# Expert sums of the first mixture layer moved from VectorE to TensorE, with a new order of steps

## The chip, the cores and the metric

The kernel runs on one core of a Trainium2 chip. The metric is the time of one execution on the device, in microseconds. A core has a TensorE (PE, matrix products), a VectorE (DVE), a ScalarE (ACT), a GpSimd (POOL) and DMA queues, of which SyncE (SP) issues most here. Each engine runs its own instructions in the order in which they stand, and semaphores tie the engines together.

## What is computed

Two layers, each a graph attention over 16 graphs of 512 nodes with 256 features, followed by a mixture of experts. The part that the change touches is the mixture of the first layer: four experts, of which each token takes two. Cut to what matters:

```python
    # first layer, experts; x is (16*512, 256) after a layer norm
    logits = x @ router_w + router_b
    topw, topi = jax.lax.top_k(logits, 2)
    topw = jax.nn.softmax(topw, axis=-1)
    mask = zeros((t, 4)).at[arange(t)[:, None], topi].set(topw)
    h = jax.nn.silu(jnp.einsum('td,edh->teh', xf, expert_w) + expert_b)
    comb = jnp.einsum('te,teh->th', mask, h)
    out = comb @ out_w + out_b
    y = xf + out          # then an RMS norm, and a residual
```

Around it stand, for every graph: layer norm, attention with a softmax over linked nodes (layer 0), the mixture above, layer norm, attention that keeps the 16 largest weights of a row (layer 1), layer norm, and the router of a second mixture of eight experts, whose rows are scattered to DRAM and worked off after the last graph.

## The kernel before

The work has two stages. In the first, the 16 graphs go through everything up to the second router; in the second, a loop over 72 tiles of 256 rows computes the eight experts. The change touches the first stage alone.

The first stage is a software pipeline written out by hand. It has 18 cycles. In cycle n an engine runs steps of graph n (written "0:"), of graph n-1 ("1:") and of graph n-2 ("2:"); the table `CYCLE` lists them for each engine, and the engine runs them in just that order. From cycle 2 to cycle 15 all three graphs are there, which makes 14 full cycles. A graph of 512 nodes is four tiles (t0 to t3) of 128 rows, and a half (h0, h1) is two of them. The three graphs in flight have buffers 0, 1 and 2; buffer 1 lies within a large tile called `late`, so the profile shows that name for many things of every third graph.

PSUM has eight banks. `BANK_NO` gives each matrix result a bank, and a PE step that writes a bank waits until the last result in that bank has been read.

The steps of which the prediction speaks:

- DVE `stats0` (mean and variance of the input), `elu0h0`, `elu0h1` (end of attention 0 and new statistics, L1075, L1080, L957), `stats1h0/h1` (L1005), `xn1h0/h1` (L1011, normalised rows for the experts), `xl1h0/h1` (L1087, low half of their float16 split), `sd0` (L1018 to L1030, five small instructions), `logits0` (L1091 and `gates`, L972 to L980), `top0` (`gates_end`, L986 to L994: the gate values), `g0` to `g3` (L1111 and L1113: for each tile one scaled copy and three multiply-adds, which sum the four gated experts), `max1h0/h1` and `kth0/kth1` (L1037, L1041, L1053: the 16 largest of a row), `keep1t0..t3` (L1062, L1064), and at the end `logits1`, `top1` and `slots` (L1167 writes where each row is to go).
- PE `xn1` (L708, transposes), `logits0` (L782), `row0` (L738), `z0` to `z3` (L790, L793: for each tile two groups of seven products with 512 columns, a bank each), `combh0/h1` (L708, transposes of the gated sum), `outh0/h1` (L806, L808), `p` (L763, transposes), `attn` (L773), `s` (L748, L749), `sd0` (L730), `wh` (L755), `logits1` (L816), `choice` (L825, L828).
- ACT `z0..z3` (L630, SiLU of a bank of 512 columns), `comb`, `xt` (L568), `exp` (L606, L607), `pt` (L611), `attn` (L616, L617), `link` (L574).
- POOL `stats0`, `stats1h0/h1` (L489, L491 and others: the reciprocal root of a variance), `split0/split1` (L501, L503, L507: each splits a block of the second mixture's weights into two float16 halves; 24 of them, two in each of cycles 0 to 11), and `send` (L535: eight indirect DMAs that scatter the rows of a graph; it waits for `slots`).

## Time and profile before

| | us |
|---|---|
| median of 3 runs | 1808.22 |
| lowest and highest | 1806.38, 1808.38 |
| the profiled execution | 1805.85 |
| its span | 1803.7 |
| TensorE busy in the span | 1610.8 |
| VectorE busy in the span | 1360.9 |

The profile is of one execution. "Busy" is the time in which at least one instruction of an engine runs. In a timeline, a start, a duration and the count of merged instructions are given, and in brackets how long the engine stood idle before and who ended that. A matrix product's duration includes its latency; how fast products follow one another is read from the starts. A float32 product with a general right side appears as two instructions in the trace and as one in the list of the program's order; a transpose appears as one in both. The second stage begins at about 1100 us.

### The profile page before, as it was taken

To read this page: it belongs to the slowest core of one execution; us is meant where nothing else is said; L and a number is where in the kernel's file an instruction comes from. 1 tells how busy PE (TensorE), PEld (TensorE's weight loads), DVE (VectorE), ACT (ScalarE), POOL (GpSimd) and SP (SyncE) were. 2 spreads that over 40 slices of the span, in tenths; PEclk is the share of its full clock that TensorE was granted. 3 is DMA by queue.
4 is the path that set the end of the run, shared out by engine and by line. 5 is a ranking of instruction groups with operands and counts; after the bars stand their busy time and mean duration, and the time that the engine had idled before them with its cause. 6 is when DMAs were issued, how large, how long until landed. Compare 5 with 4: busy or idle time off the path is not lost.

```text
span 1803.7 us, 37556 instructions
## 1 busy us (share of the span) xinstructions
PE 1610.8 (89%) x10749; PEld 1197.6 (66%) x10797; DVE 1360.9 (75%) x4269; ACT 1124.8 (62%) x2442; POOL 602.9 (33%) x645
## 2 busy tenths in 40 slices
PE   3789889988988988989999884599999999999997
PEld 2456565566656656656666553488888888888886
DVE  2588999899899899888988867366666666666665
ACT  1566666666666657667766543366666666666665
POOL 1223353354244344323312323133333333333333
PEclk9889889889988988989998886799999999999999
DMA  5211221231232122111200321343333333333333
GB/s 155 70 53 39 86 89 54 71 106 37 78 100 75 48 92 89 47 60 60 72 5 33 111 87 48 97 61 60 59 59 59 59 59 59 59 59 59 59 59 59
DMA packets 91937, 121.40 MB, mean 67 GB/s; under 512 B 9664, under 2 KB 70976, under 8 KB 91846
## 3 DMA queue, kind: packets, MB, share of 16 engines
q1 hardware_dynamic: 56262, 75.09, 13.8%
q0 software_dynamic: 27136, 36.81, 12.2%
q10 hardware_dynamic: 8448, 8.39, 1.4%
q8 instruction: 44, 0.72, 0.2%
q14 instruction: 47, 0.39, 0.1%
HBM read 66.62 MB, written 53.65 MB: 67 GB/s over the span
## 4 chain that ended last, share of the span: by engine, by line
PE 78%; DVE 14%; ACT 2%; issue 2%; DMA 2%; SPq 1%; POOL 1%; POOLq 0%; ACTq 0%; DVEq 0%
PE bank L861 20%; PE bank L773 12%; PE bank L879 11%; PE bank L793 10%; PE bank L808 4%; PE bank L763 3%; PE bank L755 3%; PE bank L708 3%; DVE top L1037 2%; PE bank L790 2%; DVE top L1053 2%; PE bank L837 2%; DVE xn L1041 2%; PE bank L876 2%; PE bank L816 2%
## 5 line engine op out<-in xcount | busy, mean ns | idle before, releaser
L861 PE MATMUL bank<-xt,f1h 128*128 128x256 f16 x2304 | 382.5, 273 | 1.6 <-DVE xt L1222 1.6
L551 POOL DMA_INDIRECT out<-whx,tsel x144 | 224.5, 1559 | 446.1 <-ACT whx L670 343.6
L861 PE MATMUL bank<-xt,late 128*128 128x256 f16 x1152 | 314.6, 273 | 0.0
L1235 DVE SCALAR_TENSOR_TENSOR S<-S 128x256 f32<-128x256 f32 x288 | 122.5, 425 | 169.5 <-ACT S L654 164.8
L861 PEld LDWEIGHTS bank<-xt,f1h 128*128 x2304 | 225.8, 98 | 28.5 <-issue 2.0
L879 PE MATMUL bank<-f2h,xn 128*128 x1152 | 213.7, 274 | 0.0
L653 ACT ACTIVATE S<-bank,bsel 128x256 f32<-128x256 f32 x288 | 136.6, 474 | 87.2 <-PE bank L861 80.9
L773 PE MATMUL bank<-whx,S 128*128 128x256 f32 x704 | 182.8, 406 | 1.2 <-ACT S L617 0.6
L879 PE MATMUL bank<-late,xn 128*128 x576 | 157.0, 273 | 0.0
L773 PEld LDWEIGHTS bank<-whx,S 128*128 128x128 f32 x704 | 138.4, 206 | 22.9 <-issue 4.0
L1237 DVE SCALAR_TENSOR_TENSOR S<-bank,bsel,S 128x256 f32<-128x256 f32 x288 | 139.4, 484 | 10.2
L517 POOL TENSOR_SCALAR nmean<-mv 128x4 f32<-128x4 f32 x32 | 6.5, 203 | 401.1 <-DVE mv L1005 400.7
L654 ACT ACTIVATE S<-bank,bsel 128x256 f32<-128x256 f32 x288 | 134.7, 468 | 0.0
L879 PEld LDWEIGHTS bank<-f2h,xn 128*128 128x128 f16 x1152 | 112.4, 98 | 28.7
L670 ACT ACTIVATE whx<-bank,gsel 128x256 f32<-128x256 f32 x144 | 60.5, 471 | 112.7 <-PE bank L879 112.7
L861 PEld LDWEIGHTS bank<-xt,late 128*128 x1152 | 112.9, 98 | 13.2
L793 PE MATMUL bank<-ewh,S 128*128 128x512 f16 x352 | 120.9, 384 | 0.0
L606 ACT ACTIVATE stage<-bank,b 128x512 f32<-128x512 f32 x88 | 60.2, 684 | 65.6 <-DVE b L1047 36.0
L535 POOL DMA_INDIRECT rows<-pay,slot x88 | 86.6, 985 | 32.3 <-issue 25.9
L763 PE MATMUL bank<-ident,S 128*128 128x128 f32 x352 | 64.5, 320 | 35.4 <-DVE S L1064 32.8
L1037 DVE MAX8 top<-bank 128x8 f32<-128x512 f32 x128 | 83.3, 688 | 11.6 <-PE bank L749 11.4
L658 ACT ACTIVATE xn<-S 128x256 f16<-128x256 f32 x216 | 89.5, 414 | 1.1 <-DVE S L1237 1.1
(283 smaller groups left out, 3733.1 us busy)
## 6 DMA issues: line engine op xcount, KB each, us to landing
pay<-rows SPq DMA_DIRECT2D x74, 265.0 KB, 2.8
...
```

The lines of the kernel that those rows point to most:

```text
L551: eng.indirect_dma_start(out, bass.IndirectOffsetOnAxis(tsel[:, q, s:s + 1], 0), ys[q][:, s, :], None, compute_op=ALU.add).then_inc(s_add, 16)
L653: eng.activation(th[c], pmm[c][:, 0:SLOTS], ACT.Tanh, scale=0.5 / SZ, bias=bsel[:, v, c:c + 1]).then_inc(s_th, 1)
L654: eng.activation(z1[c], pmm[c][:, 0:SLOTS], ACT.Identity, scale=0.5 / SZ * SX / SZ, bias=bsel[:, v, HC + c:HC + c + 1]).then_inc(s_th, 1)
L658: eng.activation(ah[v][:, c - 1, :], av[c - 1], ACT.Copy).then_inc(s_ah, 1)
L763: ins = eng.transpose(o[:, m * P:(m + 1) * P], S[u][:, t, m * P:(m + 1) * P], ident[:, :])
L773: ins = eng.matmul(o[:, 0:D], PT[u][:, t, m, :], val[:, m, :], start=(m == 0), stop=(m == T - 1))
L793: ins = eng.matmul(o[:, :], xh[u][:, s, c, t * P:(t + 1) * P], w[:, c, g * BANK:(g + 1) * BANK], start=False, stop=(c == KC - 1 and s == 1))
L861: ins = eng.matmul(pmm[c][:, half * SLOTS:(half + 1) * SLOTS], w[:, bass.ds(e, 1), k, f:f + P].rearrange("p e f -> p (e f)"), gxh[v][:, s, ...
L879: ins = eng.matmul(o, x[q][:, c, s * P:(s + 1) * P], w[:, bass.ds(e, 1), c, :].rearrange("p e f -> p (e f)"), start=False, stop=(c == HC - ...
L1037: did(eng.max(top[:, u, t, :], bank_of(u, ("s", l, t))[:, :]))
L1235: eng.scalar_tensor_tensor(th[c], th[c], 1.0, z1[c], ALU.add, ALU.mult).then_inc(s_silu, 1)
L1237: eng.scalar_tensor_tensor(av[c], pmm[c][:, SLOTS:2 * SLOTS], bsel[:, v, 2 * HC + c:2 * HC + c + 1], th[c], ALU.add, ALU.mult).then_inc(s_ ...
```

## The change

- The experts' matrix results stay as they are. ACT computes tanh(z/2) in place of SiLU. DVE multiplies (tanh + 1) by z, reading z from its bank again, with two instructions of 512 columns for each tile (new steps `z0` to `z3` on DVE). The factor 1/2 and the scale are put in the gate values.
- ACT builds, for each tile, four 128x128 diagonal matrices, the identity scaled by the gate of an expert (new steps `diag0` to `diag3`). They lie in `DG`, two tiles at a time.
- PE multiplies the hidden rows (stationary) by these diagonals and sums over the experts in PSUM, eight float32 products of 128 columns for each tile (new steps `cb0` to `cb3`). This gives the gated sum already transposed, so that the transposes `combh0/h1` on PE go.
- `g0` to `g3` on DVE go.
- A bank of the experts is free when DVE has read it, no longer when ACT has. The load of a graph's input waits for `cb`, no longer for the end of gating.
- `CYCLE` and `BANK_NO` are new for all engines.

```diff
-        1: attn0t2 0: link 2: exp1t0 exp1t1 0: xt0h0 xt0h1 xn0 1: attn0t3 2: exp1t2 pt1t0 exp1t3 pt1t1 attn1t0 pt1t2 0: row0
+        0: link 1: attn0t1 pt0t3 attn0t2 attn0t3 0: xt0h0 xt0h1 2: exp1t0 exp1t1 1: xh1h0 xh1h1 0: xn0 row0 1: top0 diag0 z0
+        diag1 z1 z2 diag2 2: exp1t2 1: diag3 z3 combh0 2: pt1t0 exp1t3 0: exp0t0 exp0t1 1: combh1 0: exp0t2 1: yh0 2: pt1t1 0:
...
             if k[0] == "z":
                 return s_hid, 2 * T, k[1] * 2 + k[2] + 1
...
+                elif name.startswith("diag"):
+                    t = int(name[-1])
+                    eng.wait_ge(s_gate0[u], at(i, 1, 1))
+                    if t >= 2:
+                        eng.wait_ge(s_cbd[u], at(i, T, CB_FIRST + t - 1))
+                    for e in range(E0):
+                        ins = eng.activation(DG[u][:, t % 2, e, :], ident[:, :], ACT.Copy, scale=gate0[:, u, t, e:e + 1])
+                    ins.then_inc(s_diag[u], 1)
...
-                        eng.activation(staging(("z", t, g)), b[:, :], ACT.Silu, scale=1.0 / SZ).then_inc(s_hid[u], 1)
+                        eng.activation(staging(("z", t, g)), b[:, :], ACT.Tanh, scale=0.5 / SZ).then_inc(s_tanh[u], 1)
...
-                elif name.startswith("comb"):
-                    h = int(name[-1])
-                    eng.wait_ge(s_used[u], at(i, 2 * T, USED_FIRST + (2 * h + 2) * 2))
-                    turn_rows(("comb", h), h, comb[u])
+                elif name.startswith("cb"):
+                    t = int(name[-1])
+                    eng.wait_ge(s_hid[u], at(i, 2 * T, 2 * t + 2))
+                    eng.wait_ge(s_diag[u], at(i, T, t + 1))
+                    if t % 2 == 0:
+                        bank_for(("cb", t // 2))
+                    o = bank_of(u, ("cb", t // 2))
+                    for c in range(KC):
+                        for e in range(E0):
+                            hid = stage_of(u, ("z", t, e // 2))
+                            f = (e % 2) * D + c * P
+                            ins = eng.matmul(o[:, c * 2 * P + (t % 2) * P:c * 2 * P + (t % 2 + 1) * P], hid[:, f:f + P],
+                                             DG[u][:, t % 2, e, :], start=(e == 0), stop=(e == E0 - 1))
+                    ins.then_inc(s_cbd[u], 1)
...
-                        if ex == 0:
-                            ins = eng.tensor_scalar(o, hid, gt, 0.0, ALU.mult, ALU.add)
-                        else:
-                            ins = eng.scalar_tensor_tensor(o, hid, gt, o, ALU.mult, ALU.add)
...
+                elif name[0] == "z":
                     t = int(name[1:])
+                    for g in range(2):
+                        z = staged(("z", t, g))
+                        eng.wait_ge(s_tanh[u], at(i, 2 * T, t * 2 + g + 1))
+                        eng.scalar_tensor_tensor(z[:, :], z[:, :], 1.0, bank_of(u, ("z", t, g))[:, :], ALU.add, ALU.mult).then_inc(s_hid[u], 1)
```

How the order changes is shown at three places, in the program's own lists. A line number after the change stands 4 to 24 above the one of the same code before it.

First place, GpSimd, one full cycle, from the scatter of a graph's rows (`send`, the DMA) on. Before:

```order
L535 DMA rows<-pay,slot 67840x265 x8
L517 TENSOR_SCALAR nmean<-mv 128x4
L489 TENSOR_SCALAR ve<-mv 128x4
L491 TENSOR_TENSOR rstd<-ve,mhalf 128x4
L521 TENSOR_TENSOR shift<-nmean,rstd 128x4
L501 TENSOR_SCALAR late<-late 128x1024
L503 CAST f2h<-late 128x1024
L507 TENSOR_TENSOR late<-late,f2h 128x1024
L489 TENSOR_SCALAR ve<-mv 128x2
L491 TENSOR_TENSOR rstd<-ve,mhalf 128x2
```

After:

```order
L539 DMA rows<-pay,slot 67840x265 x8
L493 TENSOR_SCALAR ve<-mv 128x2
L495 TENSOR_TENSOR rstd<-ve,mhalf 128x2
L493 TENSOR_SCALAR ve<-mv 128x2
L495 TENSOR_TENSOR rstd<-ve,mhalf 128x2
L521 TENSOR_SCALAR nmean<-mv 128x4
L493 TENSOR_SCALAR ve<-mv 128x4
L495 TENSOR_TENSOR rstd<-ve,mhalf 128x4
L525 TENSOR_TENSOR shift<-nmean,rstd 128x4
L505 TENSOR_SCALAR late<-late 128x1024
L507 CAST f1h<-late 128x1024
L511 TENSOR_TENSOR late<-late,f1h 128x1024
```

The two `stats1` steps (the 128x2 pairs) stood behind the scatter, `stats0` and a split; now they stand right behind the scatter, and both splits of a cycle come after them.

Second place, VectorE, a full cycle, from the end of `top0` (the gate) on. Before:

```order
L992 TENSOR_TENSOR g<-oh,w 128x64
L994 TENSOR_TENSOR gate<-g 128x32
L1111 TENSOR_SCALAR late<-late,gate 128x256
L1113 SCALAR_TENSOR_TENSOR late<-late,gate 128x256 x3
L1111 TENSOR_SCALAR late<-late,gate 128x256
L1113 SCALAR_TENSOR_TENSOR late<-late,gate 128x256 x3
L1075 SCALAR_TENSOR_TENSOR S<-S 128x2x256
```

After (L1060 to L1070 is `max1h1`, L1125 is the new step `z`):

```order
L1015 TENSOR_TENSOR g<-oh,w 128x64
L1017 TENSOR_TENSOR gate<-g 128x32
L1125 SCALAR_TENSOR_TENSOR late<-late,bank 128x512 x2
L1060 MAX top<-bank 128x8 x2
L1064 MATCH_REPLACE xn<-top,bank 128x512 x2
L1065 TENSOR_TENSOR mrow<-top,whx 128x2
L1067 SCALAR_TENSOR_TENSOR mx<-mrow 128x2
L1069 TENSOR_TENSOR b<-whx,mx 128x2
L1070 SCALAR_TENSOR_TENSOR b<-whx,mx 128x2
L1125 SCALAR_TENSOR_TENSOR late<-late,bank 128x512 x2
L1076 MAX top<-xn 128x8 x2
```

The two `g` steps were adjacent; now `max1h1` of another graph stands between the `z` steps of tiles 0 and 1.

Third place, TensorE after the change, the end of `z1` and `cb0` (L820) with bank numbers; before, `z2` followed on `z1` with no step between. The first half of `z1` went to bank 2:

```order
L803 MATMUL bank2<-brow,ones 128x512
L806 MATMUL bank2<-ewh,S2 128x512
L806 MATMUL bank2<-ewl,S2 128x512
...
L820 MATMUL bank2<-S2,stage02 128x128 x2
L820 MATMUL bank2<-S2,stage12 128x128 x2
L820 MATMUL bank2<-S2,stage02 128x128 x2
L820 MATMUL bank2<-S2,stage12 128x128 x2
L803 MATMUL bank3<-brow,ones 128x512
```

`cb0` writes the bank that the first half of `z1` wrote, and stands between `z1` and `z2`.

## Rows read from the trace of the kernel before

**Rows 1.** The page: busy time and share of the span of each engine.

```profile
PE 1610.8 (89%) x10749; PEld 1197.6 (66%) x10797; DVE 1360.9 (75%) x4269; ACT 1124.8 (62%) x2442; POOL 602.9 (33%) x645
```

**Rows 2.** Stretches: ends, length, busy time of PE, PEld, DVE, ACT, POOL, granted clock, DMA.

```profile
503.60:568.50 64.90, 58.74 (x320) 39.91 (x322) 58.21 (x190) 43.15 (x87) 25.55 (x33) 0.92 0.23 75
...
576.00:579.00 3.00, 2.74 (x14) 2.66 (x13) 2.93 (x7) 2.29 (x6) 2.85 (x3) 0.50 0.00 0
```

**Rows 3.** Timeline of TensorE in that cycle: start, duration, line, tiles, idle time before.

```profile
510.73 3.21 PE L730 MATMUL bank<-urw,xt 128*128 128x2 f32 x16 [2.62 <-ACT xt L568]
...
522.61 1.89 PE L773 MATMUL bank<-whx,S 128*128 128x256 f32 x8
524.34 0.60 PE L763 MATMUL bank<-ident,S 128*128 128x128 f32 x4
524.78 1.89 PE L773 MATMUL bank<-whx,S 128*128 128x256 f32 x8
...
538.00 0.39 PE L790 MATMUL bank<-brow,ones 3*128 3x512 bf16 x1
...
539.72 0.38 PE L790 MATMUL bank<-brow,ones 3*128 3x512 bf16 x1
...
550.58 1.85 PE L816 MATMUL bank<-urw,xt 128*128 128x8 f32 x16
552.36 0.28 PE L806 MATMUL bank<-brow,unscale 3*128 3x256 bf16 x1
```

**Rows 4.** Timeline of VectorE in that cycle, at the borders of steps.

```profile
503.82 1.34 DVE L1037 MAX8 top<-bank 128x8 f32<-128x512 f32 x2 [0.35 <-PE bank L749]
...
507.12 1.29 DVE L1053 MAX8 top<-xn 128x8 f32<-128x512 f32 x2
...
517.80 0.17 DVE L1018 TENSOR_TENSOR sd0c<-bank,rstd 128x8 f32<-128x8 f32 x1
...
518.69 0.68 DVE L1062 SCALAR_TENSOR_TENSOR stage<-stage,S 128x512 f32<-128x512 f32 x1
...
532.16 0.17 DVE L1091 SCALAR_TENSOR_TENSOR lg<-bank,rb 128x16 f32<-128x16 f32 x1
...
533.80 0.69 DVE L1075 SCALAR_TENSOR_TENSOR S<-S 128x512 f32<-128x512 f32 x1
...
535.91 0.15 DVE L986 TENSOR_SCALAR den<-e 128x4 f32<-128x4 f32 x1
...
537.06 0.35 DVE L1111 TENSOR_SCALAR late<-late,gate 128x256 f32<-128x256 f32 x1
...
540.87 0.68 DVE L1075 SCALAR_TENSOR_TENSOR S<-S 128x512 f32<-128x512 f32 x1
```

**Rows 5.** Timeline of GpSimd: end of a send, what follows it, and a `stats1`.

```profile
572.59 0.96 POOL L535 DMA_INDIRECT rows<-pay,slot  x1 [0.30 <-issue]
573.58 0.21 POOL L517 TENSOR_SCALAR nmean<-mv 128x4 f32<-128x4 f32 x1
...
575.42 1.05 POOL L501 TENSOR_SCALAR late<-late 128x1024 f32<-128x1024 f32 x1
...
577.66 2.12 POOL L507 TENSOR_TENSOR late<-late,f2h 128x1024 f16<-128x1024 f32 x1
...
589.54 0.75 POOL L491 TENSOR_TENSOR rstd<-ve,mhalf 128x2 f32<-128x2 f32 x1
```

**Rows 6.** Timeline of VectorE in the second cycle: one instruction of `sd0`.

```profile
65.41 2.03 DVE L1024 CAST dpart<-sd0c 128x4 bf16<-128x4 f32 x1
```

**Rows 7.** Timeline of GpSimd at the same moment.

```profile
65.29 2.12 POOL L507 TENSOR_TENSOR late<-late,f1h 128x1024 f16<-128x1024 f32 x1
```

**Rows 8.** Groups by line: shape, count, then busy us and mean ns of one.

```profile
L630 ACT ACTIVATE xin<-bank 128x512 f32<-128x512 f32 x44 | 26.3, 597 | 42.5 <-PE bank L793 40.2 <-DVE whx L1113 2.2
...
L635 ACT ACTIVATE S<-whx 128x256 f32<-128x256 f32 x44 | 17.9, 409 | 17.2 <-DVE whx L1122 17.2
...
L625 ACT ACTIVATE e<-dif 128x4 f32<-128x4 f32 x32 | 6.5, 204 | 2.8 <-DVE dif L976 2.8
```

More of the change, by code:

```diff
@@ L62 @@
     "tensor": order("""
-        0: xn0h0 2: s1t0 s1t1 1: attn0t3 2: s1t2 s1t3 0: xn0h1 sd0 2: p1t0 p1t1 attn1t0 0: row0 2: p1t2 attn1t1 p1t3 attn1t2
-        0: s0t0 s0t1 1: xn1h0 xn1h1 2: attn1t3 1: logits0 z0 z1 z2 combh0 2: xn3h0 1: z3 2: xn3h1 0: s0t2 s0t3 1: combh1 outh0
-        2: logits1 1: outh1 0: p0t0 p0t1 2: choice 0: attn0t0 p0t2 1: xn2h0 0: attn0t1 1: xn2h1 wh0 wh1 wh2 0: p0t3 1: wh3 0:
-        attn0t2 1: row1"""),
+        1: attn0t3 0: xn0h0 xn0h1 2: s1t2 0: sd0 1: xn1h0 xn1h1 2: s1t3 1: logits0 0: row0 1: z0 z1 cb0 z2 cb1 z3 2: p1t0 0:
@@ L67 @@
+        s0t0 s0t1 1: cb2 0: s0t2 s0t3 1: cb3 outh0 outh1 2: p1t1 attn1t0 p1t2 0: p0t0 1: xn2h0 2: attn1t1 p1t3 attn1t2 attn1t3
+        1: xn2h1 wh0 wh1 2: xn3h0 xn3h1 1: wh2 wh3 2: logits1 0: p0t1 1: row1 0: attn0t0 2: choice 1: s1t0 s1t1 0: p0t2
+        attn0t1 p0t3 attn0t2"""),
     "vector": order("""
-        0: stats0 2: max1h0 kth0 max1h1 kth1 keep1t0 keep1t1 0: sd0 2: keep1t2 keep1t3 1: stats1h0 elu0h1 stats1h1 xn1h0 xn1h1
-        xl1h0 xl1h1 0: max0h0 1: logits0 2: elu1h0 1: top0 g0 g1 2: elu1h1 1: g2 g3 0: max0h1 keep0t0 2: stats3 1: yh0 0:
@@ L70 @@
-        keep0t1 2: logits1 0: keep0t2 1: yh1 x2h0 x2h1 2: top1 1: stats2 2: slots 0: keep0t3 elu0h0 1: sd1"""),
+        0: stats0 2: max1h0 1: elu0h0 stats1h0 elu0h1 stats1h1 xn1h0 xn1h1 xl1h0 xl1h1 0: sd0 2: kth0 1: logits0 top0 z0 2:
+        max1h1 1: z1 2: kth1 keep1t0 keep1t1 1: z2 2: keep1t2 1: z3 0: max0h0 max0h1 keep0t0 keep0t1 1: yh0 2: keep1t3 1: yh1
+        x2h0 0: keep0t2 1: x2h1 stats2 2: elu1h0 elu1h1 stats3 1: sd1 0: keep0t3 2: logits1 top1 slots"""),
     "scalar": order("""
-        1: attn0t2 0: link 2: exp1t0 exp1t1 0: xt0h0 xt0h1 xn0 1: attn0t3 2: exp1t2 pt1t0 exp1t3 pt1t1 attn1t0 pt1t2 0: row0
@@ L94 @@
 NST = 2
-BANK_AT = {k: n for n, k in enumerate(BANKS)}
+BANK_AT = {k: n for n, k in enumerate(k for k in BANKS if k[0] != "cb")}
 STAGE_NO = dict(STAGED)
@@ L173, in build @@
                  + [xin[u][:, 2 * k:2 * k + 2, :].rearrange("p a b -> p (a b)") for k in range(2)] for u in range(U)]
+        DG = [S[u][:, 2:4, :].rearrange("p k (e n) -> p k e n", e=E0) for u in range(U)]
         stats, mv = sb("stats", [P, U, T, 6]), sb("mv", [P, U, T, 2])
@@ L317, in bank_read @@
                 return s_xl, H, k[2] + 1
-            if k[0] in ("xn", "comb"):
-                use = 1 if k[0] == "comb" else k[1]
+            if k[0] in ("xn", "cb"):
+                use = 1 if k[0] == "cb" else k[1]
                 return s_xt, 4 * H, use * H + k[-1] + 1
@@ L579, in step @@
                     h = int(name[-1])
-                    turned(filled(("comb", h)), h)
+                    eng.wait_ge(s_cbd[u], at(i, T, CB_FIRST + 2 * h + 2))
+                    turned(bank_of(u, ("cb", h)), h)
                 elif name.startswith("wh"):
```

43 lines of the change are left out of this document (15 added, 28 removed).

## The prediction

> **What bounds the kernel now.** Start with the page's busy shares: TensorE 89%, VectorE 75%, ScalarE 62% of the span [rows 1]. They mix two stages, so the next view is the stretches. In one full cycle of the first stage, 64.9 us from one graph's `link` to the next, TensorE is busy 58.7 us and VectorE 58.2, ScalarE 43.2 and GpSimd 25.6 [rows 2]. No engine has a large reserve but ScalarE. The period is a loop of waits: TensorE and VectorE hand work to each other, and when both are near 60 us a bad hand-over shows at once. The timeline of TensorE shows its largest hole, 2.62 us before L730, and behind it a spell at half clock: 16 small float32 products take 3.21 us there and 1.85 at full clock [rows 3], and a stretch of it has a granted clock of 0.50, that is 1.2 instead of 2.4 GHz [rows 2]. The cycle's mean of 0.92 makes that spell 0.16 x 64.9 = 10.4 us, with TensorE busy in it for about 8, so about 4 of the 58.7 us are owed to the clock and the cycle holds some 54.7 us of TensorE work at full clock. ScalarE is not the limit, so what is saved or added there counts only where another engine stands behind it.
>
> **What each part adds and removes, per graph.**
> - VectorE loses `g0` to `g3`. Two of them take 540.87 - 537.06 = 3.81 us [rows 4], so four take about 7.6. It gains eight instructions of 512 columns. The nearest rows are MAX8 and multiply-add instructions of 512 columns, 0.68 each, which start 0.60 apart when they don't depend on each other (two MAX8 take 1.34) [rows 4]: 8 x 0.62 = 5.0. Net -2.6 us.
> - TensorE loses eight transposes. Four take 524.78 - 524.34 = 0.44 [rows 3], so -0.9. It gains 32 float32 products of 128 columns, 64 instructions in the trace. No such row exists. From below they are bounded by the load of the stationary operand, which sets the 8-column float32 products: 1.78 / 16 = 0.111 us [rows 3]. From above, 256-column ones take 1.73 / 8 = 0.217 [rows 3]. Half the columns cost half of that, 0.108, so if the load hides, as it does behind 256 columns, it is 0.11; if it doesn't, 0.22. I take 0.11: 7.1 us, and keep 14.1 as the upper end. Net +6.2: 60.9 us at full clock.
> - ScalarE keeps eight instructions (tanh for SiLU, 0.60 each [rows 8]) and gains 16 of 128 columns with a scale from SBUF. Bounds are 0.20 (4 columns) and 0.41 (256) [rows 8]; by columns 0.30, and less from start to start, so 0.27: +4.3 us. Exp and tanh need no reload of a function table in the new program's list (one load in all, 33 before). ScalarE stays near 45 us.
> - The second stage and the DMAs stay as they are. The input load waits for `cb3` instead of gating, but a graph's input is needed nearly two cycles later; cost nothing.
>
> Floors for a cycle are then TensorE 60.9 and VectorE about 58. The higher of the two has not fallen: VectorE's 58.2 was the larger one at full clock before. All depends on the new order, so I follow its longest loop.
>
> **The loop, step by step.** Let S be the end of `slots` on VectorE in a cycle.
>
> 1. *S to z0.* The scatter behind `slots` is eight DMAs of 0.96 + 0.30 us, and GpSimd goes on at once after the last (573.58) [rows 5]; with its start about 10.6 us. In the new order both `stats1` stand right behind it, at about 1.07 each (0.75 for the root and 0.3 around it [rows 5]): 12.7. Then `xn1h1` 0.7, its transposes and hand-over 0.6, ScalarE's read 0.6 [rows 8], `xl1h1` 0.7, hand-overs 0.2: S + 15.6. VectorE alone would be there 2 us earlier, so GpSimd is the last releaser. TensorE takes `row0` before `z0`, and `row0` waits for `sd0`, which stands behind `xl1h1` and takes 0.9 [rows 4]; with `row0` and its hand-over, z0 starts at S + 17.0.
> 2. *z0 to cb0.* `cb0` needs bank 2, which the first half of `z1` filled, so it waits for VectorE's `z1`. After `xl1h1` VectorE does `sd0` 0.9, `kth0` 1.2 (two MAX8), `logits0` 533.80 - 532.16 = 1.64, `top0` 537.06 - 535.91 = 1.15 [rows 4]: 4.9, and z0 started 1.4 after `xl1h1`, so the gate is there 3.5 us after that start. Then, strictly in line: `diag0` 1.1 and half a tanh 0.6 on ScalarE, `z0` 1.3 on VectorE, `max1h1` 507.12 - 503.82 = 3.3 [rows 4], half of `z1` 0.65 and the hand-over: 10.6. TensorE has only `z0` and `z1` to do meanwhile, and half of one is 539.72 - 538.00 = 1.72 [rows 3], so 6.9. It stands for 3.7 us.
> 3. *cb0 to S.* From here TensorE hardly waits. Its 60.9 us less what lies outside (z0 and z1 6.9; two `p` at 0.44 and three `attn` at 1.73, 6.1; four `xn` at 0.44, 1.8; `sd0` 1.8; four `s` steps of two 512-column products, at 1.72 / 7 = 0.25 each, 2.0; `logits0` and `row0`, small ones, some 0.9) leave 41.4. Short waits for `comb` 0.3, and `choice` to the end of `slots` 1.2, an estimate from six small instructions of some 0.2 each like those of `sd0` [rows 4]: 42.9.
>
> Sum 17.0 + 10.6 + 42.9 = 70.5 us against 64.9: +5.6 in a full cycle.
>
> **What the splits add.** GpSimd's split instructions hold some of VectorE's back. In the second cycle `sd0`'s copy, which takes 0.17 elsewhere, took 2.03 us, from 65.41 to 67.44, while a split's last instruction ran from 65.29 to 67.41 [rows 6, 7]. Before, `sd0` normally lies away from the splits. In the new order the first split begins after `stats1` and `stats0` (575.42 - 573.58 = 1.84 [rows 5]), at S + 14.6, and ends some 4.4 us later, at S + 19.0; `sd0` begins at S + 15.6 and its four dependent small instructions run into it. It ends when the split does, near S + 19.3 in place of S + 16.5: +2.8, and `row0`, z0 and the gate move with it. The second split waits for its weights and falls on work that it doesn't hold. So 73.3 us in a cycle with splits. The GPSIMD Engine Reference of the Trainium skill (section Specifications) says that GpSimd shares its SBUF interfaces with VectorE and contends with instructions in a two-port mode or with two SBUF inputs; rows 6 and 7 agree with it. By that rule also `top0`'s small two-input instructions could be held, which would make it 75 or more, while the new `z` steps, which read PSUM, would not be.
>
> **The sum.** Ten of the 14 full cycles (2 to 11) have splits: 10 x 8.4 + 4 x 5.6 = 106. The cycles 1 and 16, where one graph is missing, get some 2.5 each: 5. Together +111: 1805.9 + 111 = 1917 for an execution like the profiled one, which lies 0.13% under the median, so 1919.
>
> **The rivals.**
> - *The splits don't meet `sd0`.* The order of small instructions may slip by a few tenths so that they pass. Then 5.6 in all cycles: 14 x 5.6 + 5 = 83, 1891. For it: before, only one of 16 `sd0` was held. Against: they lay elsewhere.
> - *Half clock reaches the work behind the hole.* TensorE stands 3.7 us before `cb0`, longer than the 2.62 after which it ran at half clock before. If the spell falls on z0 and z1, the hole swallows it, as I assume. If it falls on `cb0`, `z2`, `cb1`, up to 4 us more a cycle: 1917 + 56 = 1973.
> - *The float32 products of 128 columns cost 0.22.* +7.1 on the path in 16 graphs: 1917 + 113 = 2030. Against: loads hide behind 256 columns and behind transposes of 128.
> - *Faster.* The two waits that I put in the loop don't bind: the gate comes early enough that `max1h1` and `z1` are done when `z1` ends on TensorE, and `stats1` is not behind the scatter. Then the cycle is bound by TensorE's 60.9 plus a us of hand-overs, and without holes the clock stays full: 14 x (61.9 - 64.9) = -42, 1766. It decides at 5.9 us taken out of steps 1 and 2. For it: VectorE loses 2.6 us, ScalarE 33 table loads. Against: in steps 1 and 2 each wait is one of order alone, and their durations are measured.
> - *The change doesn't do what it says.* If TensorE's new work merely fills holes, the time is the same, 1808. Its holes are 6.2 us and the new work 6.2, but only with the holes in the right place.
>
> **Chances.** Forecast (1900 to 1940) 0.42; no contention, or slips in my favour (1845 to 1900) 0.20; clock or more contention (1940 to 1985) 0.17; beyond that 0.06; slower by less than 37 us 0.04; faster 0.09; same 0.02. The range from 1845 to 1985 holds 0.79. A measurement of this kernel can tell about 0.2% from no change. Faster 0.09, same 0.02, slower 0.89.
>
> **What would show it.** Right: a period near 73 us in the first twelve cycles and 70 to 71 later; TensorE idle 3 to 4 us before `cb0`, ended by VectorE's `z`; GpSimd's `stats1` starting at once after the eighth DMA of `send`; `sd0`'s copies at 1 to 2 us under a split; 64 product instructions at 0.11 us a graph. Wrong: a period under 65; a `cb0` that starts right behind `z1`; `stats1` waiting for VectorE; `cb` products at 0.2 us; a second spell at clock 0.50 in the cycle.

## The result, and the profile after

The changed kernel takes 1940.72 us (median of three runs, 1937.41 to 1942.08) against 1808.22: **slower by 7.33%**, ratio 1.0733 with a 95% interval of [1.0714, 1.0752]. The profiled execution has a span of 1940.0 us against 1803.7, so 136.3 us have to be found.

The page of the changed kernel, the lines that answer to [rows 1], the granted clock in 40 slices and the chain that ended last:

```profile
PE 1720.2 (89%) x11646; PEld 1277.2 (66%) x11693; DVE 1329.2 (69%) x4141; ACT 1161.4 (60%) x2666; POOL 602.5 (31%) x645
...
PEclk9879899899898898899899899679999999999999
...
PE 69%; DVE 12%; POOL 7%; issue 5%; ACT 3%; DMA 2%; SPq 1%; POOLq 0%; ACTq 0%; DVEq 0%
PE bank L884 17%; PE bank L902 10%; PE bank L806 8%; PE bank L786 7%; PE bank L820 7%; POOL rows L539 6%; PE bank L831 4%; PE bank L768 3%; PE bank L721 3%; PE bank L803 2%; PE bank L776 2%; PE bank L860 2%; PE bank L899 1%; DVE dpart L1051 1%; DVE top L1060 1%
```

VectorE has 31.7 us less to do than in [rows 1] and TensorE 109.4 more. The chain names what stands on the path: the new products (L820) with 7%, GpSimd's scatter (L539) with 6%, and one small copy of `sd0` (L1051) with 1% of the span.

The timeline of ScalarE at `link`, which divides the span: first three rows of the changed kernel, then three of the kernel before.

```profile
55.88 1.90 ACT L578 ACTIVATE late<-adj 128x2048 bf16<-128x2048 int32 x1
...
121.97 1.90 ACT L578 ACTIVATE link<-adj 128x2048 bf16<-128x2048 int32 x1
...
1076.07 1.90 ACT L578 ACTIVATE link<-adj 128x2048 bf16<-128x2048 int32 x1
```

```profile
60.16 1.91 ACT L574 ACTIVATE late<-adj 128x2048 bf16<-128x2048 int32 x1
...
115.38 1.89 ACT L574 ACTIVATE link<-adj 128x2048 bf16<-128x2048 int32 x1
...
954.88 1.89 ACT L574 ACTIVATE link<-adj 128x2048 bf16<-128x2048 int32 x1
```

Up to the first of them the changed kernel is 4.3 us ahead. The next cycle takes 66.1 us against 55.2 (+10.9), the thirteen full cycles 954.1 against 839.5 (+114.6, 8.8 each), and what is left 863.9 against 848.8 (+15.1). The second stage has not changed, so the loss is in the loop.

One cycle of the changed kernel as stretches (the columns of [rows 2]; the first row answers to its first), then two pieces of it:

```profile
563.80:639.20 75.40, 67.15 (x375) 45.57 (x378) 56.02 (x184) 45.35 (x99) 25.40 (x32) 0.89 0.21 64
576.00:586.00 10.00, 6.71 (x44) 3.44 (x45) 8.32 (x31) 3.94 (x8) 6.00 (x8) 0.50 0.20 50
...
595.60:598.90 3.30, 3.30 (x14) 2.09 (x13) 3.23 (x8) 0.00 (x0) 0.00 (x0) 0.50 0.02 5
```

The clock is at 0.50 (1.2 GHz) twice in this cycle. The second piece lies on the first combined products and on `z2`, behind a wait. Of the six cycles from 269 to 713 us only every third has it: those take 75.4 us, this one among them, and the two between take 73.7 and 72.8.

The timelines of GpSimd, VectorE and TensorE in that cycle:

```profile
573.08 0.96 POOL L539 DMA_INDIRECT rows<-pay,slot  x1 [0.30 <-issue]
574.11 0.19 POOL L493 TENSOR_SCALAR ve<-mv 128x2 f32<-128x2 f32 x1
...
578.03 1.05 POOL L505 TENSOR_SCALAR late<-late 128x1024 f32<-128x1024 f32 x1
...
580.27 2.12 POOL L511 TENSOR_TENSOR late<-late,f1h 128x1024 f16<-128x1024 f32 x1
```

```profile
563.64 0.17 DVE L1175 CAST slot<-slotf 128x8 int32<-128x8 f32 x1
...
575.14 0.73 DVE L1034 TENSOR_SCALAR late<-late,mv,rstd 128x256 f32<-128x256 f32 x2 [1.41 <-POOL rstd L495]
...
580.44 1.98 DVE L1051 CAST dpart<-drest 128x4 bf16<-128x4 f32 x1
...
589.98 0.69 DVE L1125 SCALAR_TENSOR_TENSOR late<-late,bank 128x512 f32<-128x512 f32 x1 [1.06 <-ACT late L643]
590.59 1.29 DVE L1060 MAX8 top<-bank 128x8 f32<-128x512 f32 x2
...
593.78 1.28 DVE L1125 SCALAR_TENSOR_TENSOR late<-late,bank 128x512 f32<-128x512 f32 x2
...
639.04 0.17 DVE L1175 CAST slot<-slotf 128x8 int32<-128x8 f32 x1
```

```profile
582.77 0.59 PE L751 MATMUL bank<-identb,dpart 128*3 128x128 bf16 x4 [2.39 <-DVE dpart L1053]
583.28 0.60 PE L803 MATMUL bank<-brow,ones 3*128 3x512 bf16 x1
...
594.61 2.89 PE L820 MATMUL bank<-late 128*128 128x128 f32 x16 [1.85 <-DVE late L1125]
...
601.46 1.95 PE L820 MATMUL bank<-late 128*128 128x128 f32 x16
```

Read it as a loop. `slots` ends at 563.81. The scatter's last DMA ends near 574.1 and `stats1` starts in the same instant; VectorE stood 1.41 us for `stats1` before it starts `xn1` (575.14). The split begins at 578.03; `sd0`'s copy takes 1.98 us and ends when the split's instructions do. TensorE stands 2.39 us before `row0`, z0 starts at 583.28. `z0` leaves VectorE at 590.67, then come 3.2 us of `max1h1`, then `z1` (593.78), and `cb0` starts at 594.61 behind 1.85 us of idle time. `slots` ends again at 639.21. The 1.85 us ahead of `cb0` stand in every cycle from 226 to 595 us, the lower clock behind them in two of six.

The same three steps, as means over six cycles (graphs 3 to 8, all with splits), worked out from those rows of each trace: *S to z0* from the end of `slots` to the first L803, *z0 to cb0* to the first L820, *cb0 to S* to the next end of `slots`. The last column is the time at 1.2 GHz in a cycle, from the clock's record in the trace. Kernels without `cb0` have the last two steps as one.

| kernel | ratio to before | S to z0 | z0 to cb0 | cb0 to S | cycle | at 1.2 GHz |
|---|---|---|---|---|---|---|
| before | 1 | 32.9 | 31.9 | | 64.8 | 10.2 |
| after | 1.0733 | 19.5 | 10.9 | 43.6 | 74.0 | 13.7 |
| e1 | 1.0550 | 19.5 | 8.8 | 43.3 | 71.6 | 13.7 |
| e2 | 1.0604 | 17.2 | 11.1 | 43.6 | 71.9 | 11.4 |
| e3 | 1.0752 | 16.3 | 12.8 | 45.4 | 74.5 | 16.5 |
| e4 | 1.0459 | 19.5 | 10.9 | 40.1 | 70.5 | 13.7 |
| e5 | 1.0622 | 17.2 | 8.8 | 47.5 | 73.5 | 14.2 |
| e6 | 1.0510 | 15.9 | 11.1 | 43.6 | 70.5 | 10.2 |
| e9 | 1.0464 | 17.2 | 8.7 | 44.1 | 70.0 | 10.2 |
| e12 | 1.0656 | 17.2 | 8.3 | 49.5 | 75.0 | 23.9 |
| e7 | 1.0582 | 32.9 | 10.4 | 28.4 | 71.7 | 10.2 |
| e8 | 1.0284 | 33.3 | 10.4 | 24.7 | 68.5 | 13.1 |
| e10 | 1.0132 | 30.8 | 11.1 | 23.9 | 65.9 | 8.0 |
| e11 | 1.0198 | 31.0 | 37.3 | | 68.3 | 11.9 |

For before and e11 the number in the column *z0 to cb0* is the whole way from z0 to the end of `slots`. The lower four and "before" use the old order, in which other work stands between `slots` and z0, so a step is compared only within one order. The intervals of the ratios are about 0.0018 to either side (e11 0.0026, e12 0.0023, e5 0.0029). Gains and losses between two kernels are given below as the difference of their ratios times 1808 us.

### The profile page after: what moved, and what is told of

Read it like the earlier page. It is cut to its first block, busy times and chain, and to the rows that moved or that the text cites. A ratio compares the mean times of both kernels' runs of the same rounds, so it can differ in the third digit from the quotient of the medians.

```text
span 1940.0 us, 39381 instructions
## 1 busy us (share of the span) xinstructions
PE 1720.2 (89%) x11646; PEld 1277.2 (66%) x11693; DVE 1329.2 (69%) x4141; ACT 1161.4 (60%) x2666; POOL 602.5 (31%) x645
## 3 DMA queue, kind: packets, MB, share of 16 engines
q1 hardware_dynamic: 56262, 75.09, 13.8%
q0 software_dynamic: 27136, 36.81, 11.4%
## 4 chain that ended last, share of the span: by engine, by line
PE 69%; DVE 12%; POOL 7%; issue 5%; ACT 3%; DMA 2%; SPq 1%; POOLq 0%; ACTq 0%; DVEq 0%
PE bank L884 17%; PE bank L902 10%; PE bank L806 8%; PE bank L786 7%; PE bank L820 7%; POOL rows L539 6%; PE bank L831 4%; PE bank L768 3%; PE bank L721 3%; PE bank L803 2%; PE bank L776 2%; PE bank L860 2%; PE bank L899 1%; DVE dpart L1051 1%; DVE top L1060 1%
## 5 line engine op out<-in xcount | busy, mean ns | idle before, releaser
L666 ACT ACTIVATE S<-bank,bsel 128x256 f32<-128x256 f32 x288 | 136.3, 473 | 88.2 <-PE bank L884 83.3
L786 PE MATMUL bank<-whx,S 128*128 128x256 f32 x704 | 168.9, 388 | 1.1 <-ACT S L624 1.1
L493 POOL TENSOR_SCALAR ve<-ss 128x2 f32<-128x2 f32 x32 | 11.9, 372 | 501.1 <-ACT S L648 346.1
L1245 DVE SCALAR_TENSOR_TENSOR S<-bank,bsel,S 128x256 f32<-128x256 f32 x288 | 139.4, 484 | 10.2
L786 PEld LDWEIGHTS bank<-whx,S 128*128 128x128 f32 x704 | 130.1, 194 | 20.5 <-ACT S L624 2.2
L806 PE MATMUL bank<-ewh,S 128*128 128x512 f16 x352 | 133.8, 423 | 0.0
L539 POOL DMA_INDIRECT rows<-pay,slot x88 | 86.7, 985 | 89.2 <-DVE slot L1175 65.7
L1060 DVE MAX8 top<-bank 128x8 f32<-128x512 f32 x128 | 84.1, 689 | 20.8 <-PE bank L762 20.8
L1249 DVE TENSOR_TENSOR xn<-S,xn 128x256 f16<-128x256 f32 x216 | 89.6, 415 | 0.0
L495 POOL TENSOR_TENSOR rstd<-ve,mhalf 128x4 f32<-128x4 f32 (+1 forms) x80 | 78.4, 981 | 6.7
```

The source lines that it names most:

```text
L539: eng.indirect_dma_start(rows, bass.IndirectOffsetOnAxis(slot[:, u, k, t:t + 1], 0), pay[u][:, t, :], None).then_inc(s_scat[u], 16)
L666: eng.activation(th[c], pmm[c][:, 0:SLOTS], ACT.Tanh, scale=0.5 / SZ, bias=bsel[:, v, c:c + 1]).then_inc(s_th, 1)
L786: ins = eng.matmul(o[:, 0:D], PT[u][:, t, m, :], val[:, m, :], start=(m == 0), stop=(m == T - 1))
L806: ins = eng.matmul(o[:, :], xh[u][:, s, c, t * P:(t + 1) * P], w[:, c, g * BANK:(g + 1) * BANK], start=False, stop=(c == KC - 1 and s == 1))
L1060: did(eng.max(top[:, u, t, :], bank_of(u, ("s", l, t))[:, :]))
L1245: eng.scalar_tensor_tensor(av[c], pmm[c][:, SLOTS:2 * SLOTS], bsel[:, v, 2 * HC + c:2 * HC + c + 1], th[c], ALU.add, ALU.mult).then_inc(s_ ...
```

## The experiments

The theory: in the new order the loop is a serial chain of these three steps, so whatever shortens one shortens the cycle, and the new products are paid in full. The rival: something beside the chain (TensorE's total work, the clock) sets the period, and a shorter step is given back.

### e1: z1 ahead of max1h1 on VectorE

```diff
-    ... logits0 top0 z0 2: max1h1 1: z1 2: kth1 keep1t0 ...
+    ... logits0 top0 z0 z1 2: max1h1 kth1 keep1t0 ...
```

> Theory (the order puts VectorE's z1 behind max1h1, and cb0 and all TensorE work behind it waits for z1): with z1 ahead of max1h1 on VectorE, cb0 starts where z1 ends on TensorE, the 1.85 us of idle time before it go, and with them the second spell at half clock over cb0 and z2. Gain 2 to 5 us in each of some 15 cycles, so 1940 - 50, about 1890 (1865 to 1910). Rival A (TensorE's added 6 us a graph are the whole loss, the wait only fills with them): no change, 1935 to 1945. Rival B (max1h1 and the keep steps, now 3.3 us later, are waited for by z3 or by exp1t2 instead): 1925 to 1945, with a new TensorE wait before z3.

`max1h1` now comes after `z1` and directly ahead of `kth1`.

1905.28 us (1902.06 to 1905.9), ratio 1.0550: 33 us of the 132 are back. The step z0 to cb0 lost 2.1 us, the others moved by 0.3 at most, and none of the six cycles has the second spell at the lower clock. The wait for `z1` behind `max1h1` was on the path.

### e2: the first split waits for the gate of the graph before

```diff
                 def split(n):
...
+                    g = n // 2 - 1
+                    if n % 2 == 0 and g >= 0:
+                        eng.wait_ge(s_gate0[g % U], g // U + 1)
```

> The first split of a cycle also waits for the gate values of the graph before, so that it starts after sd0 and top0. Theory (a split holds back sd0's small VectorE instructions and with them row0 and z0): sd0 ends 2.6 us sooner in the cycles with splits, some 11 of them: 1940 - 28, about 1912 (1900 to 1922). Rival (z0 to cb0 is set by the half clock, so z0 starting sooner only lengthens the wait or the spell): under 8 us of gain, 1932 to 1942.

1915.05 us (1911.94 to 1918.56), ratio 1.0604: 23 us back. S to z0 lost 2.3 us. So the price that the prediction put on the split beside `sd0` (2.8) was there.

### e3: the scatter behind the stats

```diff
-        1: stats1h0 stats1h1 0: stats0 split0 split1 1: x2h0 x2h1 stats2 2: stats3 send"""),
+        1: stats1h0 stats1h1 0: stats0 3: send 0: split0 split1 1: x2h0 x2h1 stats2 2: stats3"""),
...
-            for n in range(B + U - 1):
+            for n in range(B + U):
```

> GpSimd's send (eight scatters, 10 us) moves behind the next cycle's stats1 and stats0 and ahead of the splits. Theory (stats1 waits for the scatter, and the splits behind it hit sd0): xn1 comes 1.5 to 2 us sooner in all cycles, and sd0 is free in the cycles with splits, 4.4 together: 11 x 4.4 + 4 x 1.8 = 56, about 1884 (1870 to 1900). Rival A (VectorE's own work before stats1 is as late as the scatter): only the splits' part, 1905 to 1915. Rival B (the scatter is then in the way of the splits and of x2): no gain or a loss, 1935 to 1960.

1941.57 us (1937.54 to 1943.53), ratio 1.0752, with an interval that overlaps that of the change: nothing gained, where 1884 us was expected. The step it was made for did shrink, by 3.2 us, but the other two took back 3.7. The timelines of GpSimd, VectorE and TensorE of e3 say how:

```profile
592.14 2.12 POOL L511 TENSOR_TENSOR late<-late,f1h 128x1024 f16<-128x1024 f32 x1
```

```profile
592.34 1.94 DVE L1065 TENSOR_TENSOR mrow<-top,whx 128x2 f32<-128x2 f32 x1
```

```profile
595.48 3.75 PE L820 MATMUL bank<-late 128*128 128x128 f32 x16 [3.64 <-DVE late L1125]
```

The splits had moved behind the scatter, and one now met `max1h1`: an instruction on 128x2 took 1.94 us where the same one takes 0.15, `z1` and `cb0` came later, TensorE stood 3.64 us, and then ran the first products at the lower clock, 3.75 us for 16 in place of 1.95. The same contention had only changed its victim. The loop of cycles now runs once more, as the last graph's scatter comes a cycle later.

### e6: as e3, the first split held until z1 is done

```diff
+                    g = n // 2 - 1
+                    if n % 2 == 0 and g >= 0:
+                        eng.wait_ge(s_hid[g % U], g // U * 2 * T + 4)
```

> As e3 (send behind the splits' stats, ahead of the splits), and split0 waits besides until z1 of the graph before has left VectorE, so that no split lies beside max1h1. Theory: what e3 won ahead of row0 (3.7 us a cycle) it lost because the split came beside max1h1 and z1; with that cover gone z0 to cb0 is back at 11.4 us or less and the time is 1885 to 1905, with 1895 the likeliest. Rival: it is the longer stretches of TensorE's lower clock that took the gain, whatever the split does: 1930 to 1945. A late split holds x2 and the next graph's start: above 1945.

1897.57 us (1894.79 to 1898.26), ratio 1.0510: 44 us below e3. With the victim out of the way S to z0 keeps its gain, at 15.9, and the other two steps are those of e2. That settles e3: the scatter was on the path, and its gain had been given back by the split. Against e2 the scatter by itself is worth 1.3 us a cycle, near the 1.41 us that VectorE stood for `stats1`.

### e4: half of the products

```diff
                     for c in range(KC):
-                        for e in range(E0):
+                        for e in range(2):
```

> The cb steps sum two of the four experts, so the output is not the reference's; 32 product instructions a graph are left out and all else stays. Theory (from cb0 on TensorE is the path, product by product): 32 x 0.11 = 3.5 us less in 16 graphs: 1940 - 56, about 1884 (1875 to 1900). Rival (the path from cb0 on runs over ScalarE and VectorE and the products fill holes): 1930 to 1942.

The kernel leaves out two of the four experts. 1888.23 us (1886.14 to 1889.22), ratio 1.0459: 49 us less, all in the step cb0 to S (-3.5 us a cycle). 32 product instructions were taken away; at full clock 16 take 601.46 to 603.34 with the next one starting there, 0.117 each, so the 32 are worth 3.8 us. They are paid nearly in full.

### e5: e1 and e2 together

```diff
-    ... logits0 top0 z0 2: max1h1 1: z1 2: kth1 keep1t0 ...
+    ... logits0 top0 z0 z1 2: max1h1 kth1 keep1t0 ...
...
+                        eng.wait_ge(s_gate0[g % U], g // U + 1)
```

> The two gains of the first runs put together: z1 ahead of max1h1 on VectorE (35 us by itself) and split0 held until the gate of the graph before is done (26 us by itself). They lie in different steps of the loop: the one between the diagonals and the first product of the combined rows, the other between the end of the slots and z0. Theory that the loop is a serial chain of these steps: the gains add, 1941 - 35 - 26 = 1880, 1870 to 1892. Rival that another path is close behind (TensorE's own work, 1720 us busy of 1940): the sum stays above 1895. Further rival: the split now runs beside max1h0 or the z tiles and gives some back, 1890 to 1905.

1918.59 us (1911.27 to 1921.8), ratio 1.0622: 13 us slower than e1 alone and no faster than e2 (the intervals overlap), where 1880 us was expected. Both steps have their short length (17.2 and 8.8), and cb0 to S has grown by 4. In its trace the *second* split of the cycle, which waits for a load and starts 8.9 us after the first, lies beside the last small instructions of `max1h1`, ahead of `kth1`; first GpSimd, then VectorE, then TensorE:

```profile
370.72 2.13 POOL L514 TENSOR_TENSOR late<-late,f2h 128x1024 f16<-128x1024 f32 x1
```

```profile
370.76 2.11 DVE L1073 SCALAR_TENSOR_TENSOR b<-whx,mx 128x2 f32<-128x2 f32 x1
```

```profile
375.51 0.60 PE L806 MATMUL bank<-brow,ones 3*128 3x512 bf16 x1 [2.95 <-DVE S L1090]
```

`kth1` and `keep1` come late, TensorE stands 2.95 us ahead of a tile of the experts and the clock falls as it ends.

### e9: as e5, the second split held until z3 is done

```diff
+                        else:
+                            eng.wait_ge(s_hid[g % U], g // U * 2 * T + 8)
```

> As e5, and the second split of a cycle (split1) waits besides until z3 of the graph before has left VectorE. In e5's trace the second split lay at 368.5 to 372.9 beside kth1's small two-input instructions (one took 2.11 us where e1's took 0.15), keep1 and z2 came 2.1 to 2.3 us later, z3 then waited 2.33 us, and TensorE had a second spell at the lower clock of 6.83 us. Theory that this alone took the gain: the step from the end of the slots to z0 stays at 17.7 us as in e5, the step from the first combined product to the slots is back at e1's 43.3, so the time is about 1905 - 2.3 x 10 = 1882, 1870 to 1892. Rival that another cause ended e5's gain (TensorE's own work): 1905 to 1920. Rival that the later split holds x2's small instructions behind it on GpSimd or max0's on VectorE: 1895 to 1915.

1889.6 us (1887.32 to 1890.1), ratio 1.0464: 29 us below e5, inside what the theory gave. One wait on GpSimd undid the loss, so it was the second split. This is the fastest of the float32 kernels in the new order that sum all four experts; it has no wait of TensorE of over 0.8 us between `cb0` and `outh0` in the cycle that I followed, and it is still 84 us above the kernel before.

### e7: the new operations in the old order

The order and the banks of the kernel before, with `cb0` to `cb3`, `diag` and the new `z` in the places of gating and of the transposes:

```diff
-        0: s0t0 s0t1 1: xn1h0 xn1h1 2: attn1t3 1: logits0 z0 z1 z2 combh0 2: xn3h0 1: z3 2: xn3h1 0: s0t2 s0t3 1: combh1 outh0
+        0: s0t0 s0t1 1: xn1h0 xn1h1 2: attn1t3 1: logits0 z0 z1 z2 cb0 cb1 2: xn3h0 1: z3 2: xn3h1 0: s0t2 1: cb2 0: s0t3 1: cb3 outh0
```

> The change's operations (tanh, diagonal tiles, sum on TensorE, all in float32) in the order, and the banks, of the kernel before. It tells the operations from the order. Theory that the price is TensorE's 16 x 4 more products and the two more engine steps ahead of them (some 6 us of TensorE work a graph, of which the old order hides a part): 3 to 6 us a graph in 16 graphs, 1808 + 50 to 95 = 1855 to 1905. Rival that the order made for the new operations is worth its place and the old one does not fit them: 1941 or above. Rival that the operations cost nothing and the order all: 1800 to 1820.

1910.16 us (1909.79 to 1915.83), ratio 1.0582. S to z0 is what it was, 32.9, and z0 to S went from 31.9 to 38.8. Of the 7.3% some 5.8% come with the operations when the old order is kept, and the other 1.5% with the order as the change has it. The loss of 6.9 us a cycle is near what the added products cost by themselves: 64 at 0.117 are 7.5 us, less the 0.9 of the transposes that go. With its waits moved as in e9 the new order is 1.2% better than e7, but e7's splits stand where they stood, and the old order in float32 with moved splits was not run; with float16, where both orders were, the old one is ahead by 5% (e10, e12).

### e8: as e7, hidden rows and diagonals in float16

```diff
-                        eng.scalar_tensor_tensor(z[:, :], z[:, :], 1.0, bank_of(u, ("z", t, g))[:, :], ALU.add, ALU.mult)
+                        eng.scalar_tensor_tensor(z[:, :].bitcast(F16)[:, 0:BANK], z[:, :], 1.0, bank_of(u, ("z", t, g))[:, :], ALU.add, ALU.mult)
...
```

The lines left out put the diagonals in float16 as well, have the products read both so, and take the scale back when ScalarE copies the sum.

> As e7, with the hidden rows and the diagonal tiles in float16 (their scale is taken back in the copy of the combined rows), so that a product of a 128-wide diagonal is a single pass; the rounding of the hidden rows to float16 is what is changed in the computation. Theory: TensorE's extra work falls from some 7.1 us a graph to about 2, less the 0.9 of transposes that are gone, and VectorE has 2.6 us less than before: 1780 to 1815, with 1800 the likeliest. Rival: the two more steps ahead of the first product (diagonal, tanh) are the price and not the products: within 15 us of e7.

1856.97 us (1854.64 to 1863.53), ratio 1.0284: 54 us below e7, though 42 above the upper end of what I expected. The timeline of TensorE of e8, at the combined products and at the wait behind them:

```profile
434.18 0.61 PE L820 MATMUL bank<-S,stage 128*128 128x128 f16 x8
434.63 0.61 PE L820 MATMUL bank<-S,xin 128*128 128x128 f16 x8
435.08 0.61 PE L721 MATMUL bank<-ident,late 128*128 128x128 f32 x4
436.86 0.38 PE L803 MATMUL bank<-brow,ones 3*128 3x512 bf16 x1 [1.18 <-DVE stage L1125]
```

Eight products start within 0.45 us, 0.056 each. A float32 product is two instructions in the trace, 0.23 together, so the 32 of a graph fell from 7.5 us to 1.8. The note "FP8 and Floating Point Precision" of the Trainium skill (TensorE Precision Notes) says that true float32 takes four passes through the array; four times 0.056 is 0.22, and these rows agree. But only 3.2 us a cycle reached the time: where the products had stood, TensorE now waits for VectorE's `z` (1.18 us here), and more of the cycle is at the lower clock.

### e10: as e8, the splits behind the stats, the first behind the gate

```diff
-        0: stats0 1: split1 stats1h0 stats1h1 0: split0 2: stats3 1: x2h0 x2h1 stats2 2: send"""),
+        0: stats0 1: stats1h0 stats1h1 0: split0 split1 2: stats3 1: x2h0 x2h1 stats2 2: send"""),
...
+                    g = n // 2 - 1
+                    if n % 2 == 0 and g >= 0:
+                        eng.wait_ge(s_gate0[g % U], g // U + 1)
```

> As e8 (old order, float16 hidden rows and diagonals), with both splits of a graph behind the small stats instructions of GpSimd and the first of them held until the gate of the graph before is ready; the rounding of the hidden rows to float16 is what is changed in the computation. In e8's trace one split held two small instructions of kth1 by 0.8 and 1.95 us ahead of keep1, the other held the second xn of x1 (2.24 us against 0.70), both on the way from slots to z0. Theory: that way falls from 34 us by 2.5 to 4 us in 12 cycles, 1857 - 30 to 48 = 1809 to 1827, likeliest 1815. Rival that the way is set by TensorE and the lower clock and not by those two: 1845 to 1860. Rival: the whole 4.3 us and a shorter spell at the lower clock: 1790 to 1805, as fast as the kernel before.

1829.72 us (1826.95 to 1831.85), ratio 1.0132 [1.0114, 1.0150]: 27 us below e8, just outside the range expected, and the best kernel with the new operations. S to z0 lost 2.5 us. It is still 1.3% above the kernel before.

### e11: the kernel before with moved splits

```diff
-        0: stats0 1: split1 stats1h0 stats1h1 0: split0 2: stats3 1: x2h0 x2h1 stats2 2: send"""),
+        0: stats0 1: stats1h0 stats1h1 0: split0 split1 2: stats3 1: x2h0 x2h1 stats2 2: send"""),
...
+                    g = n // 2 - 1
+                    if n % 2 == 0 and g >= 0:
+                        eng.wait_ge(s_hid[g % U], g // U * 2 * T + 1)
```

The order of GpSimd is that of e10. The first split waits for another thing: for the first hidden rows out of ScalarE, where e10 waits for the gate.

> The kernel before with the same two moves of the splits (behind the small stats; the first held until the first hidden rows of the graph before leave ScalarE), none of the change's operations. Its gates are VectorE instructions with both inputs in SBUF, which a split beside them holds. Theory: the way from slots to z0 (33.2 us) falls by 2.5 to 4 us in 12 cycles as in e10, and the gates give 1 to 4 us of it back, since they lie between z2 and the combined rows: 1780 to 1815, likeliest 1800. Rival: the held gates cost more than the way gains, 1815 to 1840. Rival: no part of it on the path, 1800 to 1808.

1838.65 us (1837.2 to 1851.49), ratio 1.0198 [1.0173, 1.0224]: slower than the kernel before, by the rival's mechanism. S to z0 gained 1.9 us and z0 to S lost 5.4. The timelines of GpSimd and VectorE of e11, at the gate and at the gating steps that the change removes:

```profile
491.31 2.17 POOL L510 TENSOR_TENSOR late<-late,f2h 128x1024 f16<-128x1024 f32 x1
...
500.56 2.12 POOL L510 TENSOR_TENSOR late<-late,f1h 128x1024 f16<-128x1024 f32 x1
```

```profile
491.53 2.00 DVE L997 TENSOR_TENSOR gate<-g 128x32 f32<-128x32 f32 x1
...
494.03 1.61 DVE L1116 SCALAR_TENSOR_TENSOR whx<-stage,gate,whx 128x256 f32<-128x256 f32 x3
...
500.66 3.42 DVE L1116 SCALAR_TENSOR_TENSOR whx<-stage,gate,whx 128x256 f32<-128x256 f32 x3
```

The same three instructions take 1.61 us without a split and 3.42 beside one. The first split came while `top0` still ran: `gate` took 2.00 us in place of 0.19 (e10), and two instructions ahead of it 0.87 and 0.84 in place of 0.16 each. That is 3.2 us of the 5.4, and it belongs to e11's wait, which lets the split start before the gate is done; 1.8 us belong to the gating steps. In e10 the place of the gating steps holds the new `z`, which reads PSUM. The timelines of GpSimd and VectorE of e10:

```profile
476.33 2.13 POOL L514 TENSOR_TENSOR late<-late,f2h 128x1024 f16<-128x1024 f32 x1
```

```profile
477.25 1.28 DVE L1128 SCALAR_TENSOR_TENSOR xin<-xin,bank 128x512 f16<-128x512 f32 x2
...
482.05 1.29 DVE L1128 SCALAR_TENSOR_TENSOR stage<-stage,bank 128x512 f16<-128x512 f32 x2 [1.40 <-ACT stage L646]
```

Two `z` instructions beside a split took 1.28 us together, and two without one 1.29. So the new operations leave more freedom in where to put the splits. How the kernel before does with a split held until its gate is done was not run.

### e12: e9 with float16 rows and diagonals

```diff
-                             hid = stage_of(u, ("z", t, e // 2))
+                             hid = stage_of(u, ("z", t, e // 2))[:, :].bitcast(F16)
```

> e9 (the change's own order with z1 ahead of max1h1 and both splits moved off the small two-input instructions) with the hidden rows and diagonals in float16, as e8 has them; the rounding of the hidden rows to float16 is what is changed in the computation. It says whether that order, mended, suits the new operations better than the old one does in e10 (1830). Theory: the products are on the path in both orders alike, and float16 took 53 us from e7 to e8: 1890 - 53 = 1837, 1825 to 1850. Rival that in this order TensorE's lower clock or VectorE takes over from the products: 1850 to 1880. Rival that the order comes into its own once the products are short: under 1825.

1927.0 us (1920.9 to 1928.41), ratio 1.0656: **35 us slower than e9**, with less work for TensorE (1696.2 us busy against 1730.8 in e9, in spite of more of it at the lower clock). The time lies above every range expected. First the timeline of TensorE of e12, then three stretches of its cycle:

```profile
449.37 0.39 PE L809 MATMUL bank<-brow,ones 3*128 3x512 bf16 x1 [2.92 <-DVE late L1093]
...
461.80 0.37 PE L835 MATMUL bank<-brow,unscale 3*128 3x256 bf16 x1 [3.17 <-ACT S L626]
```

```profile
416.40:491.50 75.10, 66.59 (x346) 42.14 (x346) 56.23 (x184) 45.37 (x99) 25.39 (x32) 0.84 0.21 64
...
450.80:453.90 3.10, 3.10 (x8) 0.83 (x7) 3.06 (x7) 1.51 (x5) 0.00 (x0) 0.50 0.00 0
461.00:471.00 10.00, 9.20 (x21) 5.38 (x22) 4.80 (x15) 4.36 (x11) 0.89 (x2) 0.50 0.45 133
```

and the same places in e9, its timeline and its stretches:

```profile
363.58 0.39 PE L809 MATMUL bank<-brow,ones 3*128 3x512 bf16 x1 [0.21 <-DVE S L1093]
...
374.87 0.26 PE L835 MATMUL bank<-brow,unscale 3*128 3x256 bf16 x1 [0.76 <-ACT S L626]
```

```profile
330.80:400.30 69.50, 66.15 (x378) 45.53 (x378) 56.02 (x183) 45.41 (x99) 25.49 (x32) 0.93 0.24 69
...
351.00:400.00 49.00, 47.67 (x276) 32.92 (x275) 39.38 (x118) 32.77 (x76) 14.20 (x16) 1.00 0.18 54
```

In e9 the long float32 products cover the time in which VectorE works through `kth1` and `keep1`, the wait is 0.21 us and the clock stays full from 351 to 400. In e12 the short products are done early, TensorE waits 2.92 and 3.17 us instead, and at the end of each wait a stretch at 1.2 GHz begins. Over the whole cycle TensorE stands 8.5 us against 3.4 (75.10 less 66.59, 69.50 less 66.15), and it is busy as long as in e9 although its products are shorter, since 23.9 us and not 10.2 are at the lower clock. Moreover the second split moved into small instructions of `max0`, GpSimd and then VectorE:

```profile
458.15 2.12 POOL L517 TENSOR_TENSOR late<-late,f1h 128x1024 f16<-128x1024 f32 x1
```

```profile
458.31 1.98 DVE L1075 TENSOR_TENSOR b<-sd0c,mx 128x2 f32<-128x2 f32 x1
```

How much of the 5.0 us a cycle is the clock and how much that split was not tried apart.

## Why the prediction was right, and where it was not

The forecast was 1919 us and the measured time is 1940.72. The direction and the loop were right; the time lies 0.7 us above the range that was held likeliest (1900 to 1940), in the one given to the clock or more contention (1940 to 1985). Of the 132.5 us, 111 had been forecast.

**Step 1, S to z0.** Forecast 17.0 and 2.8 for the split, 19.8; the mean is 19.5, and 17.2 with the first split out of the way (e2). GpSimd was the last releaser (VectorE stood 1.41 us before the first `xn1`, until `stats1` had written, and `stats1` had started in the instant in which the scatter ended); e6 and e2 show both parts on the path. By the rule on contention of the Trainium skill (GPSIMD Engine Reference, Specifications) `top0` might be held too; it wasn't here, as the first split ended at 582.4 and the second began at 586.8, with `top0` between them. Where a split does lie beside these instructions they are held (e11, 2.00 us for `gate`).

**Step 2, z0 to cb0.** Forecast 10.6, mean 10.9, 10.3 in the shortest cycles and 11.3 in the one shown. That `max1h1` was in the chain, e1 shows. What stood ahead of it was not as written: in the cycle shown ScalarE waited 1.15 us for the second half of z0, which TensorE worked through at the lower clock, and so VectorE's second `z` waited 1.06. The prediction let the hole swallow that spell; it lengthens the chain by up to 1.0 us. The sign of being right, TensorE idle 3 to 4 us before `cb0`, did not appear: the wait was 1.85 us, since z0 and z1 took 9.5 us and not the 6.9 of full clock.

**Step 3, cb0 to S.** Forecast 42.9, mean 43.6. In four cycles of six it is 43.0, and TensorE hardly waits, as was said: 0.8 us from `cb0` to the end of `slots` in the cycle shown. In the other two a second spell at the lower clock lies on `cb0` (2.89 us in place of 1.95) and `z2`, and the step takes 44.6. The prediction had named this spell as a sign of being wrong, and as the rival "half clock reaches the work behind the hole", with up to 4 us in each cycle. It cost 1.6 us in one cycle of three, 0.5 a cycle.

**The products** were taken at 0.11 us an instruction between bounds of 0.11 and 0.22; they measured 0.117, so the lower end held, and e4 and e8 show them on the path.

**What was mis-sized.** The thirteen full cycles lost 114.6 us where the working gives 10 x 8.4 + 3 x 5.6 = 100.8. Of the 13.8 us between, 4.2 are the kernel before, whose cycles take 64.6 us on the mean and not 64.9 (839.5 against 13 x 64.9). The other 9.6 are the change: with splits a cycle takes 74.1 us and not 73.3, without them 71.1 and not 70.5. The spells at the lower clock in steps 2 and 3 are of that size, as the six cycles measured take 72.8 us where they are shortest and 74.0 on the mean. The ends of the loop were the worse term. The prediction gave the cycles in which one graph is missing 2.5 us each; the first alone, between the first two `link`s shown, lost 10.9, and all that is outside the thirteen cycles lost 21.7 against 10.6 (5 and the fourteenth full cycle's 5.6). Those cycles had been given a third of a full cycle's loss without a look at a row. That first cycle takes 66.1 us in the change, 62.5 with half of the products (e4) and 63.8 with the first split held (e2): it gets back 3.6 and 2.3 us, as a full cycle does. That points to the same chain in it, without the slack that had been assumed.

Two numbers of the working don't follow from it, and nothing in the sum hangs on them. VectorE's floor is put at about 58 us, though 2.6 had just been taken off 58.2; it was busy 56.0 us in the cycle shown. And the rival "faster" is decided at 5.6 us (70.5 less 64.9), not at 5.9.

**The expectation that was wrong in kind** is that of e3, and with it the idea that each step can be shortened by itself. The loop is a chain, but GpSimd's splits are a load that falls on whatever VectorE does then: e3 and e5 moved it onto another link of the chain.
